# Four graph-attention layers on one core: added-edge tiles and half of the 16-bit parts made on GpSimd, middle rounds written out

**Profiler page.** How to read it: one execution, slowest core, us unless ns; L and a number is a source line. 1 busy time by engine, 2 the same in 40 slices (tenths; PEclk the granted TensorE clock), 3 DMA queues, 4 the chain that set the end, 5 groups by cost and what they waited for, 6 DMA issues and landing times. The chain is left out here.

```text
span 1511.2 us, 46310 instructions
## 1 busy us (share of the span) xinstructions
PE 1386.5 (92%) x18300; PEld 1163.5 (77%) x18300; DVE 1263.0 (84%) x2677; ACT 1127.7 (75%) x1410; POOL 583.2 (39%) x758
## 2 busy tenths in 40 slices
PE   7899999999999989999899998999899998987673
PEld 4566978788787978879787887879688796877673
DVE  3447889998899889998799987999789988897697
ACT  5467769885897859985698857978599867975292
POOL 1221342525253541544325252445425535261314
PEclk9899999999999999999999999999999999997886
DMA  3203033120613125040431206122160403201050
GB/s 127 74 1 120 27 91 93 56 87 6 168 30 101 42 59 144 2 140 7 105 94 57 86 6 156 43 73 70 39 164 1 141 7 85 43 29 57 5 127 16
DMA packets 53804, 105.01 MB, mean 69 GB/s; under 512 B 15569, under 2 KB 32082, under 8 KB 52562
## 3 DMA queue, kind: packets, MB, share of 16 engines
q1 hardware_dynamic: 53586, 101.93, 24.4%
HBM read 37.95 MB, written 4.19 MB: 28 GB/s over the span
## 5 line engine op out<-in xcount | busy, mean ns | idle before, releaser
L959 ACT ACTIVATE arena<-Q,kbig 128x1024 fp8e4<-128x1024 f32 x480 | 513.6, 1138 | 50.1 <-PE op L2618 45.9
L2502 PE MATMUL sp<-xT,aT 128*128 128x512 f32 x512 | 253.6, 619 | 22.7 <-DVE nmax L1471 14.1
L1682 DVE TENSOR_TENSOR arena<-arena,mask 128x768 int32<-128x768 int32 (+1 forms) x288 | 258.3, 910 | 4.9 <-ACT arena L959 4.4
L646 POOL TENSOR_TENSOR MVf<-MVf,RSf 128x136 f32<-128x136 f32 (+1 forms) x80 | 71.2, 890 | 406.2 <-DVE MVf L1644 367.8
L1471 DVE CUSTOM_DVE_ANT_0 arena<-sp,arena 128x1024 f32<-128x1024 f32 x128 | 156.1, 1220 | 85.6 <-ACT arena L879 83.0
L2592 PE MATMUL pj<-PCf,mask 128*128 128x136 bf16 (+1 forms) x3072 | 205.9, 228 | 12.2 <-issue 11.2
L603 POOL TENSOR_SCALAR vare<-mv 128x1 f32<-128x1 f32 x128 | 63.3, 494 | 395.2 <-DVE mv L1499 395.1
L2592 PEld LDWEIGHTS pj<-PCf,mask 128*128 128x128 fp8e4 x3072 | 199.5, 98 | 18.6 <-issue 15.9
L2613 PE MATMUL op<-PCf,arena 128*128 128x102 bf16 x4096 | 202.6, 210 | 9.6 <-DVE arena L1682 9.4
L1666 DVE TENSOR_SCALAR arena<-Q,kneg 128x1024 fp8e4<-128x1024 f32 x288 | 208.0, 779 | 2.0 <-PE op L2618 0.9
L2613 PEld LDWEIGHTS op<-PCf,arena 128*128 128x128 fp8e4 x4096 | 195.9, 98 | 13.1 <-issue 10.7
(11 more groups left out here) (134 smaller groups left out, 2014.8 us busy)
## 6 DMA issues: line engine op xcount, KB each, us to landing
Q<-QR SPq DMA_DIRECT2D x96, 512.0 KB, 6.4
adj_in<-in_adj_dram SPq DMA_DIRECT2D x64, 512.0 KB, 5.8
mask<-maskN SPq DMA_DIRECT2D x8, 1024.0 KB, 5.3
XA<-in_x_dram SPq DMA_DIRECT2D x8, 512.0 KB, 5.6
out_dram<-y_out SPq DMA_DIRECT2D x7, 512.0 KB, 8.2
mask<-maskN SPq DMA_DIRECT2D x8, 128.0 KB, 3.7
out_dram<-y_out SPq DMA_DIRECT2D x2, 256.0 KB, 2.3
att<-in_L_gnn_a_dram SPq DMA_DIRECT2D x16, 0.1 KB, 1.6
```

The costliest lines, as they stand in the source:

```text
L959: act.activation(G[:, h % 2, j, :], Q[n % NQ][:, :], ACT.Relu, scale=STEEP, bias=kbig[:, j, h:h + 1], saturate=False).then_inc(s.relu_done, 1)
L1682: dve.tensor_tensor(G_bits[:, h % 2, words], G_bits[:, h % 2, words], mask_bits[:, words], ALU.bitwise_and).then_inc(s.g_ready, 1)
L2502: pe.matmul(SP[:, n * HALF:(n + 1) * HALF], aT[:, 128 * i:128 * i + 128], xT[:, n * HALF:(n + 1) * HALF], start=True, stop=False)
```

**Starting point.**

| what | before |
|---|---|
| median of 3 runs | 1512.38 us (1511.54 to 1515.95) |
| the profiled execution: time, span | 1512.97 us, 1511.2 us |
| TensorE busy | 1386.5 us (92%), 18300 matmuls |
| TensorE weight loads | 1163.5 us (77%) |
| VectorE busy | 1263.0 us (84%), 2677 instructions |
| ScalarE busy | 1127.7 us (75%) |
| GpSimd busy | 583.2 us (39%), 758 instructions |
| mean granted TensorE clock | 0.97 of full speed |

**Computes.**

```python
# x: (8, 1024, 128) f32, adj: (8, 1024, 1024) int32 of 0 and 1
def layer0(hidden, adj, a):                      # layer 1: the same with a_0..a_3
    e = einsum('kd,bid,bjd->kbij', a, hidden, hidden)
    e = where(e >= 0, e, 0.2 * e)
    alpha = where(adj == 1, e[0], -9e15)         # adj == 2, 3, 4 take e[1], e[2], e[3]
    return matmul(softmax(alpha), hidden)
def layer2(x, adj, W, b, att_src, att_dst):      # 4 heads of 32
    xp = (x @ W.T + b).reshape(B, N, 4, 32)
    s = leaky_relu(a_src[:, :, None, :] + a_dst[:, :, :, None], 0.2)
    alpha = softmax(s + where((adj > 0) | eye, 0, -inf))
    return einsum('bhij,bjhc->bihc', alpha, xp)
# layer 3: 8 heads of 16, weights exp(-0.1*(max(adj) - adj)), masked, softmax, elu
x = layernorm(x + layer0(x, adj, a))
x = layernorm(x + layer1(x, adj, a_0, a_1, a_2, a_3))
x = layernorm(x + layer2(x, adj, W, b, att_src, att_dst))
x = layernorm(x + layer3(x, adj, adj, W3, a3))
```

**Change tried.** VectorE no longer makes the tiles `other` nor the residue and last part of k = 0; GpSimd does, with the new functions below and semaphores of their own (`res1_other`, `parts_other`). Each added-edge tile is now (adj - 1) * BIG, with BIG a power of two, and ScalarE's copy of the turned edges to the mask scales by 1 / BIG. On GpSimd, a normalisation that was (subtract, multiply) is (add, multiply) with a negated mean that it makes itself, one small operation more. Five rounds that were a hardware loop are written out on every engine. The order of calls is new on every engine, in part because calls moved.

```diff
-BIG = 4.5e16
+BIG = 2.0 ** 56
...
         @block.gpsimd
+            def edge_tile(b, g, i):
+
+                at_least(pool, ct_ready, T * b)
+                pool.wait_ge(adj_loaded[i % NA], 16 * (T // NA * b + i // NA + 1))
+                pool.sem_inc(wait_taken, 1)
+                pool.tensor_scalar(other[:, i, :], adj_in[:, i % NA, :], -1.0, BIG, ALU.add, ALU.mult)\
+                    .then_inc(other_done, 1)
...
             def root(l, b, i):
-                pool.tensor_scalar(vare[:, i:i + 1], mv[:, i, 1:2], EPS, None, ALU.add).then_inc(vare_done, 1)
-                pool.wait_ge(vare_done, T * (2 * b + l) + i + 1)
+                pool.tensor_scalar(vare[:, i:i + 1], mv[:, i, 1:2], EPS, 1.0, ALU.add, ALU.mult).then_inc(vare_done, 1)
+                pool.tensor_scalar(meanless[:, i:i + 1], mv[:, i, 0:1], -1.0, 0.0, ALU.mult, ALU.add).then_inc(vare_done, 1)
+                pool.wait_ge(vare_done, 2 * (T * (2 * b + l) + i + 1))
...
             def normal(l, b, i):
-                pool.tensor_scalar(dst[:, i, :], Z[:, i, :], mv[:, i, 0:1], rstd[:, i:i + 1],
-                                   ALU.subtract, ALU.mult).then_inc(s.x_done, 1)
+                pool.tensor_scalar(dst[:, i, :], Z[:, i, :], meanless[:, i:i + 1], rstd[:, i:i + 1],
+                                   ALU.add, ALU.mult).then_inc(s.x_done, 1)
...
+            def residue(L, b, k):
+                s, W = s23[L.layer], L.W
+                uv, rs, pc, mvv, tt = views(L)
+                at = 2 * b + 2
+                pool.wait_ge(s.uv_done, at)
+                pool.wait_ge(s.cast1, at)
+                pool.tensor_tensor(rs[:, :, :, k * W:(k + 1) * W], uv[:, :, :, k, :], pc[:, :, :, 0, k * W:(k + 1) * W], ALU.subtract)\
+                   .then_inc(s.res1_other, 1)
+
+            def last_part(L, b, k):
+                s, W = s23[L.layer], L.W
+                uv, rs, pc, mvv, tt = views(L)
+                pool.wait_ge(s.res1_other, b + 1)
+                pool.wait_ge(s.cast2, 2 * b + 2)
+                pool.tensor_tensor(pc[:, :, :, 2, k * W:(k + 1) * W], rs[:, :, :, k * W:(k + 1) * W], pc[:, :, :, 1, k * W:(k + 1) * W], ALU.subtract)\
+                   .then_inc(s.parts_other, 1)
...
@@ together, GpSimd @@
-                combine(L3, behind[0], 0)
+                residue(L3, behind[0], 0)
+                last_part(L3, behind[0], 0)
...
                 combine(L3, behind[0], 6)
+                edge_tile(*ahead, 0)
...
@@ every engine @@
-            with pool.Fori(1, B - 2) as g:
+            for g in range(1, B - 2):
                 together((g + 2, g + 2), (g + 1, g + 1), (g, g))
...
@@ ScalarE, edges @@
-                act.activation(maskN[:, j, :], CTP, ACT.Relu, bias=ones[:, 0:1], saturate=False).then_inc(ct_evac, 1)
+                act.activation(maskN[:, j, :], CTP, ACT.Relu, scale=1.0 / BIG, bias=ones[:, 0:1], saturate=False).then_inc(ct_evac, 1)
...
@@ together, VectorE @@
-                residue(L3, behind[0], 0)
...
-                last_part(L3, behind[0], 0)
...
-                edge_tile(*ahead, 0)
-                edge_tile(*ahead, 1)
-                edge_tile(*ahead, 2)
...
-                residue(L2, middle[0], 0)
...
@@ closing, VectorE @@
-                kinds_of_edges()
                 statistics(L2, last[0], 1)
...
                 cut(L3, last[0], 7, 1)
+                kinds_of_edges()
                 outputs(L3, last[0], 0)
...
@@ TensorE, products @@
                 if h == 0 and q == 0:
-                    pe.wait_ge(s.parts_done, 2 * b + 2)
+                    pe.wait_ge(s.parts_other, b + 1)
...
@@ closing, TensorE @@
                 products(L2, last[0], 3, 1)
-                spread(0)
...
                 products(L3, last[0], 7, 0)
+                spread(0)
                 products(L3, last[0], 7, 1)
```

More of the change, by code:

```diff
@@ L63, in __init__ @@
         self.first = 0 if layer == 2 else 4
+        self.kind = 1
         self.own = OWN[layer]
@@ L654, in together @@
                 root(0, middle[0], 4)
+                normal(0, middle[0], 4)
                 root(0, middle[0], 5)
-                normal(0, middle[0], 4)
                 normal(0, middle[0], 5)
@@ L713, in opening @@
                 root(0, first[0], 4)
+                root(0, first[0], 5)
                 normal(0, first[0], 4)
-                root(0, first[0], 5)
                 normal(0, first[0], 5)
@@ L723, in opening @@
                 normal(1, first[0], 0)
+                root(1, first[0], 2)
                 normal(1, first[0], 1)
-                root(1, first[0], 2)
                 root(1, first[0], 3)
@@ L785, in closing @@
                 root_half(L3, last_but_one[0], 1)
+                residue(L2, last[0], 0)
                 normal_half(last_but_one[0], 0)
+                last_part(L2, last[0], 0)
+                normal_half(last_but_one[0], 1)
                 combine(L2, last[0], 0)
@@ L1096, in opening @@
                 square(*first, 0)
+                square(*first, 1)
                 lift(0, *first, 0)
+                square(*first, 2)
+                square(*first, 3)
                 expo(0, *first, 0)
-                square(*first, 1)
                 lift(0, *first, 1)
@@ L1115, in opening @@
                 lift(0, *first, 5)
-                square(*first, 5)
                 expo(0, *first, 5)
@@ L1256, in closing @@
                 lift(1, *last, 6)
+                pt_copy(1, last[0], 4)
                 edges(last[0], 4)
-                pt_copy(1, last[0], 4)
                 expo(1, *last, 6)
@@ L1403, in _ @@
             together((2, 2), (1, 1), (0, 0))
-            with act.Fori(1, B - 2) as g:
+            for g in range(1, B - 2):
                 together((g + 2, g + 2), (g + 1, g + 1), (g, g))
@@ L1759, in together @@
                 cut(L3, behind[0], 0, 1)
+                cut(L3, behind[0], 1, 2)
+                cut(L3, behind[0], 1, 0)
+                cut(L3, behind[0], 1, 1)
                 row_max(1, *middle, 0)
-                cut(L3, behind[0], 1, 0)
                 take(L3, behind[0], 0, 0)
-                cut(L3, behind[0], 1, 2)
-                cut(L3, behind[0], 1, 1)
-                mask_sums(L3, behind[0], 1)
                 take(L3, behind[0], 0, 1)
-                pt_copy(1, middle[0], 0)
+                own_steps(L3, *behind, 2)
@@ L1768, in together @@
                 cut(L3, behind[0], 2, 0)
                 row_max(1, *middle, 1)
-                own_steps(L3, *behind, 2)
-                own_steps(L3, *behind, 3)
-                cut(L3, behind[0], 2, 2)
-                cut(L3, behind[0], 2, 1)
-                finish(1, middle[0], 0)
-                cut(L3, behind[0], 3, 2)
-                take(L3, behind[0], 1, 0)
-                cut(L3, behind[0], 3, 0)
-                mask_sums(L3, behind[0], 2)
+                take(L3, behind[0], 1, 0)
@@ L1779, in together @@
+                pt_copy(1, middle[0], 0)
+                cut(L3, behind[0], 2, 2)
+                mask_sums(L3, behind[0], 1)
+                cut(L3, behind[0], 2, 1)
+                own_steps(L3, *behind, 3)
                 take(L3, behind[0], 1, 1)
                 row_max(1, *middle, 2)
-                cut(L3, behind[0], 3, 1)
+                cut(L3, behind[0], 3, 2)
+                finish(1, middle[0], 0)
+                take(L3, behind[0], 2, 0)
+                cut(L3, behind[0], 3, 0)
@@ L1782, in together @@
                 pt_copy(1, middle[0], 1)
-                take(L3, behind[0], 2, 0)
                 own_steps(L3, *behind, 4)
                 take(L3, behind[0], 2, 1)
+                pt_copy(1, middle[0], 2)
+                cut(L3, behind[0], 3, 1)
+                cut(L3, behind[0], 4, 2)
+                finish(1, middle[0], 1)
+                mask_sums(L3, behind[0], 2)
                 row_max(1, *middle, 3)
-                finish(1, middle[0], 1)
+                take(L3, behind[0], 3, 0)
@@ L1788, in together @@
                 cut(L3, behind[0], 4, 0)
-                pt_copy(1, middle[0], 2)
+                take(L3, behind[0], 3, 1)
+                own_steps(L3, *behind, 5)
                 cut(L3, behind[0], 4, 1)
-                own_steps(L3, *behind, 5)
-                cut(L3, behind[0], 4, 2)
-                take(L3, behind[0], 3, 0)
-                cut(L3, behind[0], 5, 0)
-                take(L3, behind[0], 3, 1)
+                cut(L3, behind[0], 5, 2)
                 finish(1, middle[0], 2)
@@ L1875, in together @@
                 cut(L2, middle[0], 2, 2)
+                cut(L2, middle[0], 2, 0)
+                cut(L2, middle[0], 2, 1)
+                finish(0, ahead[0], 2)
+                take(L2, middle[0], 1, 0)
                 mask_sums(L2, middle[0], 2)
-                edge_tile(*ahead, 7)
-                row_max(0, *ahead, 4)
-                cut(L2, middle[0], 2, 0)
-                take(L2, middle[0], 1, 0)
-                cut(L2, middle[0], 2, 1)
+                pt_copy(0, ahead[0], 3)
```

(107 more changed lines are left out.)

721 lines of the change are left out of this document (367 added, 354 removed).

**Predicted.** The prediction took TensorE to bound the middle, with VectorE close behind. From 1512 us it took 14 us of TensorE's idle time and 6 us for opening, closing and borders: 1492 us, 8 times in 10 between 1466 and 1518 us.

**Outcome.** The edit cost 2.0% of the run time.

The changed kernel takes 1543.86 us (median of 4 runs, 1542.33 to 1545.84) against 1514.16 us for the kernel before in the same comparison: a ratio of 1.0195, 95% interval 1.016 to 1.0229. It is slower by some 30 us; 1492 us, faster, was forecast.

The account below looks back on a forecast made before the run.

Parts of the forecast that it names:

- What bounds the middle: Middle rounds: TensorE limits, busy 172 to 174 of each 180 us, VectorE 162; a third of its 42 us idle gained, 14 us.
- 84 us leave VectorE: On VectorE: 64 added-edge tiles, 43.2 us, and 32 residues and last parts, 41 us, go to GpSimd.
- What GpSimd pays: On GpSimd: 1.9 us per tile and 2.0 us per part, 186 us more on an engine busy for 583 us.
- Contention of 34 us: VectorE beside GpSimd's moved work: a fifth more on what overlaps, 34 us back, leaving about 50 us net relief.
- From net relief to gain: Middle rounds: of VectorE's about 50 us net relief, TensorE's cap lets through a third of its idle time, 14 us.
- Opening, closing and borders: Outside the middle and at round borders: VectorE sheds two parts (2.6 us), TensorE skips the flag's stop; 6 us gained.
- The new order and the written-out rounds: All engines: no term for the order; borders of the written-out rounds share the 6 us gain with opening and closing.
- The other side: GpSimd's wide operations slow VectorE's cuts and comparisons by a third or delay first scores and products: about 1525 us; slower 0.21.

**Why the prediction was wrong.**

The changed kernel took 1543.9 us against 1514.2 us, a ratio of 1.0195. The main cause is that GpSimd's wide operations hold up those of VectorE that begin while they run: with the same calls, waits and signals but GpSimd's moved operations cut to a few columns (from the second graph on, the rest of their results left unmade), the kernel took 1498.8 us, faster than before (0.9914), and VectorE was busy for 62.5 us less; with GpSimd kept busy on top for as long as in the change, by powers of 128x4 numbers that move hardly any data, it took 1505.1 us. So about 39 us of the 43 us between the changed kernel and the narrow one come only with wide operations, and 4 us, within the noise, with GpSimd's time.

Point by point:

- **What bounds the middle: TensorE, with VectorE close behind, worth 14 us when VectorE is relieved.** This held. With VectorE really relieved, in the narrow kernel, the rounds after the first take 172 to 174 us instead of 174 to 179, and TensorE is busy for 167.8 us of each. The six rounds take 1041.1 us instead of 1058.5, 17.4 us less. But only 7.5 us of these are idle time of TensorE, from which the 14 us were taken; the other 9.9 us are shorter busy time, at a granted clock that stood at full speed in five of the six rounds, where it was 0.98 to 0.99 in three of those before. The closeness of 14 and 17.4 is in part luck.
- **84 us leave VectorE.** This held too: the groups are gone, 43.2 us of tiles and 40.8 us of parts.
- **What GpSimd pays.** A tile was estimated at 1.9 us and takes 1.13; a part at 2.0 us and takes 2.4 to 2.7. Together 155 us, not 186. GpSimd rose by only 92 us in all. Its own older operations became shorter by 117 us, 62 of them in the normalisations, and 54 us of negated means came on top. It did have room, but room was not what mattered.
- **Contention of 34 us: this is the step that failed.** It was sized as a fifth more on what overlaps, from a comparison of 677 ns beside an idle GpSimd and 813 ns beside a busy one. Measured are 70 us more in VectorE operations of unchanged shape. A mean over 10 us of short GpSimd operations hid the mechanism: an operation isn't slowed by a share, it waits for GpSimd's to end. Begun during a wide one, a scaling of layer 1's turned rows takes 2.40 us instead of 0.48, and a cut with the mask bits 2.38 us instead of 0.95. So the groups of VectorE became shorter by 14 us together, and not by the 50 us forecast. The longer GpSimd's operation, the more one collision costs, and the forecast priced the new operations of 1.1 to 2.7 us by the old ones.
- **From net relief to gain.** The forecast took whatever VectorE was left as relief. But where the extra lands counts as well: the scaled rows stand directly ahead of layer 1's scores, and TensorE's wait for them rose from 2.2 to 15.9 us, that for the row maxima from 14.1 to 22.6 us. A VectorE with the same busy total, but its delays in front of what TensorE waits for, makes a longer round: 178.3 us where it was 174.3, at 157.3 us busy against 156.9.
- **Opening, closing and borders: 6 us of gain.** This failed too. The opening became 3.0 us longer and what lies behind the rounds 9.1 us. The term counted two parts shed by VectorE there; the calls show eight parts and 16 tiles. In the closing TensorE no longer waits 5.2 us for the spread of the flag, but it waits 10.6 us for a last part and 7.3 us for normalised rows. These two waits come with the new order: with the moved work back on VectorE, all else as changed, they are 10.1 and 7.3 us.
- **The new order and the written-out rounds.** The order was expected to matter little and the rounds to give a few microseconds. With the moved work on GpSimd but the old order and a loop the kernel took 1537.8 us (1.0166); with the new order and a loop 1546.9 us (1.0222). The two intervals meet, and the loop's meets that of the changed kernel. The new order without the moves is clearly bad, 1561.7 us. In the first round it adds a wait of TensorE of 2.6 us for a row maximum, and that round is 3 us longer than before in the narrow kernel too.
- **The other side.** The way to slower that was named, wide operations that slow cuts and comparisons by a third, was the right mechanism with 1525 us as its time. Comparisons grew by 13% and wide cuts by 11% on average, and the scalings to 2.4 times their length. It was too low by 19 us even so: 70 us came back, less than the 84 that it asked for, and the kernel still became slower.

Behind the rounds the kernel before took 338.0 us, the changed one 347.1, the moved work in the old order 342.9 and the narrow kernel 337.2: some 10 us there go with the wide operations, while waits that the new order added stayed in the narrow kernel. How much the new order cost or saved on the whole stays open, since its effect is within the noise of these runs.

The clock is a part of the path and not the first cause. From the mean granted clocks (0.967, 0.970 and 0.978 in the changed kernel, the one before and the narrow one) and the spans I estimate that stretches at half clock cost 51, 45 and 33 us. So some 18 of the 48 us between the profiled spans of the changed and the narrow kernel pass through the clock, and some 6 of the 30 us between the changed kernel and the one before. In the rounds of the changed kernel all eight such stretches come right behind waits of TensorE of 2.0 to 2.6 us; that the waits bring them about fits, but no run tests it. In the profiled executions the old order with the moved work has 0.969 at 1531.8 us and the kernel before 0.970 at 1513.0 us, so a loss of 1.2% stands at nearly the same clock.

**What to carry to other kernels.**

Moving elementwise work from a busy VectorE to an idle GpSimd is no relief in proportion: here 84 us moved and 70 us came back. Before such a move, look in the timeline for a VectorE operation that begins while a GpSimd operation of the intended length runs, take the rest of GpSimd's operation as its price, and ask which of VectorE's neighbours stand in front of the bounding engine. The Trainium skill ("Perfetto Trace Analysis", section "Optimizing Scalar/DVE Operations") warns that offloading between these two engines might not help because of their shared port, and this case is an instance with numbers.

**What the runs showed of the hardware.**

- VectorE's operation waits for the rest of GpSimd's, whatever that is. In the changed kernel a comparison, 0.74 us by itself, began at 330.49 us, 2.19 us before the end of a residue on GpSimd, and took 2.74 us. One that began at 340.28 us, 0.97 us before the end of an added-edge tile, took 1.52 us. Who begins first goes first: a comparison that began at 329.83 us, 0.12 us ahead of the residue, kept its 0.75 us, and the residue took 2.73 us, where the shortest took 2.29.
- GpSimd waits for VectorE too: its variance term on 128x1 numbers, 0.23 us at 386.31 in the kernel before, took 1.16 us there at 564.76, while VectorE made a residue (from 564.54, 1.29 us).
- Not every operation of GpSimd holds VectorE up: 145.9 us of powers on 128x4 numbers left VectorE's comparison at 814 ns, where it was 810, and a scaling that began with 1.2 us of a power to go kept its 0.48 us.
- On GpSimd the form (add, multiply) with a negated mean is faster than (subtract, multiply) for a 128x128 normalisation: the median is 452 ns in the changed kernel and 812 ns before (the shortest 438 and 793 ns). The means, 762 and 1063 ns, hold waiting for VectorE besides.
- VectorE's row maximum, which reads its scores from PSUM, kept its 1220 ns in every run, and the copies of turned weights (681 to 684 ns) theirs: those operations didn't meet the contention, whatever GpSimd did.
